# Two copies of ScalarE ahead of an exponential, and another layout of the bounce buffer, in a transformer layer

### What does this kernel compute?

```python
def _attn(q_in, k_in, v_in, wq, bq, wk, bk, wv, bv, wo, bo, causal):
    ...
    Q = (q_in @ wq + bq).reshape(Bq, Sq, H, HD)
    Kp = (k_in @ wk + bk).reshape(Bq, Sk, H, HD)
    V = (v_in @ wv + bv).reshape(Bq, Sk, H, HD)
    scores = jnp.einsum('bqhd,bkhd->bhqk', Q, Kp) / jnp.sqrt(jnp.float32(HD))
    if causal:
        mask = jnp.tril(jnp.ones((Sq, Sk), bool))
        scores = jnp.where(mask, scores, -jnp.inf)
    a = jax.nn.softmax(scores, axis=-1)
    o = jnp.einsum('bhqk,bkhd->bqhd', a, V).reshape(Bq, Sq, Dm)
    return o @ wo + bo
...
x = _layernorm(x + _attn(x, x, x, sa_wq, sa_bq, sa_wk, sa_bk, sa_wv, sa_bv, sa_wo, sa_bo, True), ln1_g, ln1_b)
x = _layernorm(x + _attn(x, encoder_output, encoder_output, ca_wq, ca_bq, ca_wk, ca_bk, ca_wv, ca_bv, ca_wo, ca_bo, False), ln2_g, ln2_b)
x = _layernorm(x + _moe(x, router_w, router_b, e_w1, e_b1, e_w2, e_b2), ln3_g, ln3_b)
```

### What does the change do?

In slot 5 ScalarE's copy of the maxima of item c+1 (first half) and its copy of the logits stand ahead of the exponential; the DMA that places the maxima is issued behind it. `minus_max` is cut in two for that. The bounce buffer's free order goes from (head in half, half, token) to (half, head in half, token). A write, one DMA with 2 KB runs, becomes two DMAs with 1 KB runs; a read moves the same bytes in runs of 8 KB and no longer of 1 KB. The counts waited for on `bounced` go from 64 to 128.

```diff
             def write_bounce(it, n, q, ready):
                 eng.wait_ge(ready, done(it))
                 for part, parts in enumerate((proj_hi, proj_lo)):
-                    eng.dma_start(bounce[it % 2, n, part].rearrange("d (g t) -> g d t", g=HC),
-                                  parts[q][:, :, :].rearrange("p c t -> p (c t)").bitcast(F32)).then_inc(bounced[it % 2], 16)
+                    for i in range(DC):
+                        eng.dma_start(bounce[it % 2, n, part].rearrange("d (c g t) -> c g d t", c=DC, g=HC)[i],
+                                      parts[q][:, i, :].bitcast(F32)).then_inc(bounced[it % 2], 16)
             def read_stack(it, n, dst, pieces):
                 for c in range(2):
                     for at, part, m in pieces:
                         at += TILE * c
-                        eng.dma_start(dst[it % NSTK][at:at + m * HD, :, :].bitcast(F32),
-                                      bounce[it % 2, n, part:part + m].rearrange("a d (g c t) -> c (a d) g t", g=HC, c=DC)[c]
+                        eng.dma_start(dst[it % NSTK][at:at + m * HD, :, :].rearrange("p g t -> p (g t)").bitcast(F32),
+                                      bounce[it % 2, n, part:part + m].rearrange("a d (c x) -> c (a d) x", c=DC)[c]
                                       ).then_inc(stacked[it % NSTK], 16)
...
-                    eng.wait_ge(bounced[stacks % 2], 64 * (stacks // 2 + 1))
+                    eng.wait_ge(bounced[stacks % 2], 128 * (stacks // 2 + 1))
...
                 a.activation(m_neg[half][it % 2][:, :], bk[0:H // 2, 0:S], ACT.Copy, scale=-1.0).then_inc(act_m, 1)
+
+            def place_maxima(it, half):
+
                 eng.wait_ge(act_m, 2 * it + half + 1)
 
                 a.dma_start(q_stack[it % NSTK][ROWS:P:TILE, 4 * half:4 * half + 4, :].bitcast(F32),
...
                 for p in range(SLOTS):
+                    if p == 5:
+
+                        if there(smax):
+                            minus_max(smax, 0)
+                        if there(norm - 1) and is_cross(norm - 1):
+                            it = norm - 1 - B
+                            eng.wait_ge(pe_lg, it + 1)
+                            a.activation(tables.lg[:, it * ST:(it + 1) * ST, :].rearrange("p t e -> p (t e)"),
+                                         misc[2][:, S:S + ST * E], ACT.Copy).then_inc(act_lg, 1)
                     if there(now):
                         exponentials(now, p)
+                    if p == 5 and there(smax):
+                        place_maxima(smax, 0)
...
                         if there(now):
                             minus_max(now, 1)
+                            place_maxima(now, 1)
...
-                    if p == 5:
-                        if there(smax):
-                            minus_max(smax, 0)
-                        if there(norm - 1) and is_cross(norm - 1):
-                            it = norm - 1 - B
-                            eng.wait_ge(pe_lg, it + 1)
-                            a.activation(tables.lg[:, it * ST:(it + 1) * ST, :].rearrange("p t e -> p (t e)"),
-                                         misc[2][:, S:S + ST * E], ACT.Copy).then_inc(act_lg, 1)
```

More of the change, by code:

```diff
@@ L448, in high_part @@
                 if q == "q" and it > 0:
-                    eng.wait_ge(bounced[(it - 1) % 2], 64 * ((it - 1) // 2 + 1))
+                    eng.wait_ge(bounced[(it - 1) % 2], 128 * ((it - 1) // 2 + 1))
                 bias = qk_bias[("c" if is_cross(it) else "s") + q]
```

### What does the profiler show before the change?

How to read it: one execution, slowest core, us unless ns; L and a number is a source line. 1 busy time by engine, 2 the same in 40 slices (tenths; PEclk the granted TensorE clock), 3 DMA queues, 4 the chain that set the end, 5 groups by cost and what they waited for, 6 DMA issues and landing times. The chain is left out here.

```text
span 1334.9 us, 32402 instructions
## 1 busy us (share of the span) xinstructions
PE 1158.7 (87%) x11271; PEld 988.3 (74%) x11271; DVE 984.1 (74%) x1749; ACT 845.7 (63%) x1676; POOL 620.2 (46%) x865
## 2 busy tenths in 40 slices
PE   4499999999999999999876139999999999999955
PEld 3377777777766676776544129999999999999833
DVE  2358787888888887878552768888888888888636
ACT  2145555545566565656442129999999999999744
POOL 3004554455545535353326253445555455544348
PEclk9689999999999999989676559999999999999979
DMA  5887888778877887867400337767777677778265
GB/s 123 157 163 167 176 174 172 162 183 186 161 184 182 171 175 171 158 153 135 96 10 16 124 118 260 230 220 233 244 240 227 226 224 236 243 225 228 77 211 182
DMA packets 169988, 234.50 MB, mean 176 GB/s; under 512 B 20256, under 2 KB 130336, under 8 KB 169888
## 3 DMA queue, kind: packets, MB, share of 16 engines
q1 hardware_dynamic: 158112, 203.77, 60.7%
q0 software_dynamic: 10048, 28.85, 6.6%
q10 hardware_dynamic: 1728, 0.53, 0.2%
HBM read 175.98 MB, written 56.39 MB: 174 GB/s over the span
## 5 line engine op out<-in xcount | busy, mean ns | idle before, releaser
L429 ACT ACTIVATE probs<-t_bank 128x768 f32<-128x768 f32 (+1 forms) x256 | 234.9, 918 | 277.2 <-PE t_bank L701 140.1
L1400 DVE TENSOR_TENSOR wl<-w_raw,wh 128x512 fp32r<-128x512 f32 x312 | 215.1, 691 | 24.1 <-ACT wh L1366 2.7
L534 DVE TENSOR_REDUCE maxima<-s_bank 128x4 f32<-128x1024 f32 x128 | 156.1, 1220 | 68.9 <-PE s_bank L674 68.1
L1366 ACT ACTIVATE wh<-w_raw 128x512 fp32r<-128x512 f32 x312 | 198.9, 639 | 6.6 <-PEq L960 6.6
L374 POOL TENSOR_TENSOR ot_lo<-ot,ot_hi 128x256 fp32r<-128x256 f32 x64 | 45.5, 732 | 320.1 <-ACT ot_hi L484 320.1
L1442 PE MATMUL h_bank<-xh,wh 128*128 128x256 f32 x624 | 180.5, 289 | 1.5 <-DVE xl L1404 1.5
L1442 PE MATMUL h_bank<-xl,wh 128*128 128x256 f32 x624 | 177.3, 284 | 0.0
L1442 PE MATMUL h_bank<-xh,wl 128*128 128x256 f32 x624 | 176.8, 283 | 0.0
L1394 DVE TENSOR_TENSOR hl<-h,hh 128x256 fp32r<-128x256 f32 x312 | 132.6, 425 | 60.0 <-ACT h L1356 54.8
L1424 PE MATMUL y_bank<-wh,hl 128*128 128x256 f32 x624 | 176.0, 282 | 0.0
L1424 PE MATMUL y_bank<-wh,hh 128*128 128x256 f32 x624 | 175.6, 281 | 0.2 <-DVE hl L1394 0.2
(11 more groups left out here) (270 smaller groups left out, 2892.3 us busy)
## 6 DMA issues: line engine op xcount, KB each, us to landing
w_raw<-in_L_xattn_e_w_dram SPq DMA_DIRECT2D x78, 1024.0 KB, 5.4
q_stack<-qk_bounce SPq DMA_DIRECT2D x64, 256.0 KB, 4.5
k_stack<-qk_bounce SPq DMA_DIRECT2D x64, 256.0 KB, 6.9
qk_bounce<-q_hi SPq DMA_DIRECT2D x32, 256.0 KB
qk_bounce<-q_lo SPq DMA_DIRECT2D x32, 256.0 KB
qk_bounce<-k_hi SPq DMA_DIRECT2D x32, 256.0 KB
qk_bounce<-k_lo SPq DMA_DIRECT2D x32, 256.0 KB
q_stack<-qk_bounce SPq DMA_DIRECT2D x64, 128.0 KB, 5.0
```

The costliest lines, as they stand in the source:

```text
L429: a.activation(probs[g % 2][:, 2 * (p % 2):2 * (p % 2) + 2].rearrange("p h a s -> p h (a s)")[:, :, 0:cols], t_bank[:, :].rearrange("p (h ...
L534: v.tensor_reduce(maxima[s][:, :, half, :, i].rearrange("p q c -> p c q"), s_bank[:, :].rearrange("p (c q k) -> p c q k", c=2, q=ST), axis ...
L1366: a.activation(piece(wh[near.parity], j), piece(w_raw[near.parity], j), ACT.Copy).then_inc(act_w, 1)
L1400: v.tensor_tensor(piece(wl[near.parity], j), piece(w_raw[near.parity], j), piece(wh[near.parity], j).bitcast(F32), ALU.subtract).then_inc( ...
```

### How long did it take before?

| what | value |
|---|---|
| time, median of three | 1343.05 us |
| the profiled execution, its own time | 1336.82 us |
| its span in the trace | 1334.9 us |
| TensorE (PE) busy | 1158.7 us, 87% |
| VectorE (DVE) busy | 984.1 us, 74% |
| ScalarE (ACT) busy | 845.7 us, 63% |
| GpSimd (POOL) busy | 620.2 us, 46% |
| PE busy from 60 to 360 us (self-attention) | 285.37 of 300 us, granted clock 0.97 |
| PE busy from 360 to 660 us (mostly cross-attention) | 276.08 of 300 us, granted clock 0.95 |
| share of the 16 DMA engines in these two stretches | 0.81 and 0.77 |

### Faster or slower?

Faster: a run takes 3.3% less time than it did.

The kernel takes 1298.14 us (median of 4 runs, 1296.95 to 1300.52) against 1342.53 us for the kernel before beside it: a ratio of 0.9674, 95% interval 0.9653 to 0.9696.

What follows compares the result with a forecast made beforehand. TensorE was taken as the limit in both attentions, so only shortening its idle time or speeding its work shows. The sum was 1343 - 19 (copy wait) - 4 (placing) + 2 (start) = 1322 us, range 1308 to 1337.

Steps and rivals of the forecast that it cites:

- the named wait: In slot 5 TensorE's output product waits behind ScalarE's copy of the maxima: 24.3 us over 60 to 660 us, some 26 overall.
- Three quarters of a wait: Share of the some 26 us expected to stay in the time, 19 us; VectorE behind the slot limits the gain.
- The clock: On TensorE in cross-attention, denser matmuls may bring more spells of lower granted clock, 0.91 in about half the 20 us windows.
- The layout: Bounce buffer's layout, mostly off the path: 4 us gained by the placing of the maxima, about 2 us lost at the start.
- an easier placing of the maxima: Fewer packets ease the DMA engines, so the placing, waited for 14.9 us in sum, may come sooner: 4 us gained.
- The loss at the start: Four more write issues per item delay the bounce some 2.4 us, costing about 2 us at the start of the pipeline.

### Why was the prediction right about the direction and wrong about the size?

**The main cause.** ScalarE's copies of the maxima and logits ahead of its exponential take away a wait of TensorE of 1.4 to 1.6 us in every steady cross-attention cycle, and with it the falls of TensorE's clock that this wait brought in about every second one. With the order alone changed the kernel took 1310.9 us, a ratio of 0.9754, or 33 of the 44 us. The layout of the bounce (8 KB runs in its reads) has the rest: alone it measured a ratio of 0.9876, 17 us.

**That the named wait is on the path, and goes: right.** The prediction took the time that TensorE waits for the copy, 24.3 us from 60 to 660 us and "some 26" in the whole run (the trace has 28.4), as the change's prize. The wait is gone, and the product starts 1.4 us after the transposes of the maxima began, no longer 3.0. Three quarters of a wait were expected to stay in the time, 19 us in all; with the order alone changed 33 were measured. It is not the wait that was sized too low: cycles without a clock fall went from 20.5 to 19.5 us, which is 1.0 of about 1.5 us, two thirds. VectorE now holds TensorE back a little: waits of the cross-attention's scores for the reductions had no row in the trace before, and are 6.5 us between 360 and 640 us after.

**The clock: wrong in sign, and the step that failed.** The prediction feared that denser matmuls would bring more spells of lower clock, took something off its 19 us for it, and put the gain from fewer spells at nothing. The trace before had the opposite: the clock was 1.00 while TensorE was fully busy, and fell to its lower level of 1.2 GHz behind two stretches of 2 us in which it was busy for 1.11 and 1.52 us. Of ten cross-attention cycles with this wait six held such a spell. Five of these took about 22.2 us against 20.5, some 1.65 us more, which is 8 us; the end of the pipeline had more spells. The proof is the kernel before with ten useless products in the gap: the output product starts as late as before (3.0 us after the transposes), the work grows, and the time falls to 1325.46 us, a ratio of 0.9866, with the clock at 1.00 from 440 to 640 us and no cycle of 22 us left. The falls behind this wait are thus worth about 18 us by themselves (12.6 between the two profiled executions). The order, whose clock is also 1.00 from 440 to 600 us, has about half of its 33 us from there, if it saves the same falls: 18 of 33 by these times, 8 of 18.3 by the cycles of steady cross-attention. The Trainium skill, "TensorE: Matmul & The Clock Gate", section "HAM oscillation — how this bites in real kernels", describes the pattern: a wait, then matmuls at half rate. It tells it of longer waits, for a DMA; here a wait of 1.4 us with matmuls around it sufficed in about every second cycle, and a gap of 0.6 us brought no fall at all (cycles of 19.85 us each, clock 1.00, with the logits' copy left behind the exponential).

**The layout: mis-sized.** It was counted as 4 us gained for an easier placing of the maxima and 2 us lost at the start for the additional writes. Alone it gave about 17 us (1327.31 against 1345.64, ratio 0.9876), some 8 of them in self-attention, where the cycles went from 18.8 to 18.3 us. The rest shows in no stage of its profile; its executions had a mean granted clock of 0.920 to 0.925 against 0.912 to 0.919 for the kernel before beside it, and what brought this is open. With 8 KB reads and undivided writes, on another chip, the gain was 7 us. The mechanism was right: in most self-attention cycles TensorE waited for the small DMA that places the maxima in the query stack, and with the layout alone this fell from 9.0 to 2.2 us between 60 and 360 us. The prediction saw 14.9 us of that wait and counted 4 of them. The loss at the start did not come: the first item's `y` was at 105.5 us and had been at 106.8.

**Which part of the layout.** Writes split in two as in the change, with reads as before, cost 6 us (1.0044). Reads in 8 KB runs with each write still one DMA gave 294.2 us in self-attention, as much as the whole layout (293.9), against 301.8. So the reads pay and the split of the writes does not. That fewer packets free the DMA engines for the maxima fits (810 us of 16 engines' time for 158112 packets, 774 for 131488, the same bytes). But SyncE also issues big reads faster (four reads of the K stack took it 1.81 us and no longer 2.53, in most cycles), and these two were not told apart. The Trainium skill, "DMA: Bandwidth & Descriptors", section "Why small descriptors are slow (HBM only)", has a fixed cost for each packet. The 810 and 774 us agree in direction; they do not show the cost of one packet.

**Both parts together.** The order alone brought self-attention nothing in its profiled execution (303.9 against 301.8 us): the copy was earlier, but the placing DMA took longer (5.2 to 6.9 us from its issue to the end of TensorE's wait, against 4.8 to 5.6), TensorE's wait for it grew from 9.0 to 15.8 us, and behind two of these waits the clock fell. With the layout changed too, the first nine cycles took 17.7 to 18.1 us, where the layout alone has 18.3: there the order does gain half a us each. From the tenth on the waits for the placing come back, and the cycles are 18.5 to 19.6 us. In steady cross-attention it is the other way round: the order has 18.3 of the 20.3 us, and the layout alone none of them (235.0 against 234.9). By their ratios the two parts sum to 50 us (0.0246 and 0.0124 of 1342.5), and they gave 44 together.

**What stays open:** the layout's worth behind self-attention, since the number of clock falls differs from run to run of one kernel (the kernel before measured 1328.67 us at a mean granted clock of 0.929 and 1343.04 us at 0.916 on one chip), and one profile of each kernel can't average them. Open is also why the placing DMA takes longer when it is issued earlier: in the cycle read, two of the bounce's writes are issued behind it then, and both ahead of it before.

### What carries over to other kernels?

A short wait of TensorE can cost more than its length where it brings the clock down: look at the granted clock in stretches of 2 us behind each recurring wait before pricing it, and try some filler matmuls there as a cheap test of how much of the cost is clock. On an in-order engine, copies that free a bank for TensorE belong ahead of an instruction that waits for TensorE, if their own inputs are there earlier. Where TensorE waits for a tiny DMA, look at the bulk transfers around it: making it start earlier gained nothing here by itself, making the bulk reads' runs larger did.

### What did the runs show of the hardware that was not expected?

- Ten additional matmuls in each cross-attention cycle made the kernel 18 us faster (ratio 0.9866), because TensorE's clock no longer fell behind the wait.
- The clock fell in only six of ten cross-attention cycles before, though each had the wait (14.3 us in the ten); a gap of 0.6 us brought no fall. With ScalarE's order alone changed, two waits of 1.4 and 1.5 us for a DMA in self-attention brought falls too.
- A DMA of 8 KB issued about a microsecond earlier in the cycle, amid the bounce's writes, took 5.2 to 6.9 us and no longer 4.8 to 5.6 to release TensorE, where TensorE waited for it: its wait for it in self-attention grew from 9.0 to 15.8 us.
